# Third attention's key, value and query products in plain fp32, and the quantised feed-forward's scaling moved to VectorE

### What does this kernel compute?

```python
# quantised feed-forward, on layernorm(x)
row_scales = max(abs(W), axis=1) / 127
Wq = clip(round(W / row_scales[:, None]), -127, 127)
Xc = clip(Xf, calib_min, calib_max)
col_scales = (max(Xc, axis=1) - min(Xc, axis=1)) / 255      # 1.0 where 0
col_zps = round(-128 - min(Xc, axis=1) / col_scales)
Xq = clip(round(Xc / col_scales[:, None]) + col_zps[:, None], -128, 127)
acc = Xq @ Wq.T - col_zps[:, None] * sum(Wq, axis=1)[None, :]
x = x + acc * col_scales[:, None] * row_scales[None, :] + bias
# third attention: 32 query heads of 16, 8 key and value heads
q = layernorm(x) @ Wq;  k = ctx @ Wk;  v = ctx @ Wv          # 512 -> 512, 128, 128
x = x + softmax(q k^T / 4) v @ Wo                             # keys of the same batch
```

### What does the change do?

The projections of keys, values and queries take the fp32 weights and the fp32 turned context (or turned rows) as they are, with one matmul in place of three; no high or low parts are made of them. They are loaded straight into tiles of their own (`wkv`, `ct`, `wq`), and only the two selection matrices still go through the staging tile; `rows`, for the turned rows of all eight tiles, takes the place of `ct` in memory. VectorE takes the feed-forward's product from PSUM and multiplies it by both scales in one instruction (`take`); ScalarE's and GpSimd's steps for it go. The order of work on each engine is changed to match: keys and values of the first half come ahead of the first feed-forward tile on TensorE and ScalarE, and GpSimd's adding of the bias waits for steps of VectorE's clipping. The stacking still uses the two parts of each projection. The core of the diff:

```diff
-        hi = sbuf(nc, part, "a2_hi", [P, NC, HT], F32R)
-        lo = sbuf(nc, part, "a2_lo", [P, NC, HT], F32R)
-        w_hi = sbuf(nc, part, "a2_w_hi", [P, NC * D], F32R)
-        w_lo = sbuf(nc, part, "a2_w_lo", [P, NC * D], F32R)
+        wkv = sbuf(nc, part, "a2_wkv", [P, NC, 2 * A2_KVD])
+        with ExitStack() as first:
+            ct = [sbuf(nc, first, f"a2_ct{h}", [P, NC, HT]) for h in range(HALVES)]
+        rows = sbuf(nc, part, "a2_rows", [P, NC, T])
+        wq = sbuf(nc, part, "a2_wq", [P, NC, D])
...
-        pieces = [(dram["a2_wkv"], w_hi[:, 0:A2_RAW], w_lo[:, 0:A2_RAW]),
-                  (ct[0][:, 0:A2_RAW], flat(hi, 0, 2), flat(lo, 0, 2)),
-                  (ct[0][:, A2_RAW:], flat(hi, 2, NC), flat(lo, 2, NC)),
-                  (dram["a2_sel_k"], sel_k[:, :, :, :].rearrange("p a b c -> p (a b c)"), None),
-                  (dram["a2_sel_q"], sel_q[:, :, :, :].rearrange("p a b c -> p (a b c)"), None),
-                  (ct[1][:, 0:A2_RAW], flat(hi, 0, 2), flat(lo, 0, 2)),
-                  (ct[1][:, A2_RAW:], flat(hi, 2, NC), flat(lo, 2, NC)),
-                  (wq[:, 0:A2_RAW], w_hi[:, 0:A2_RAW], w_lo[:, 0:A2_RAW]),
-                  (wq[:, A2_RAW:], w_hi[:, A2_RAW:], w_lo[:, A2_RAW:])]
+        pieces = [(dram["a2_sel_k"], sel_k[:, :, :, :].rearrange("p a b c -> p (a b c)"), None),
+                  (dram["a2_sel_q"], sel_q[:, :, :, :].rearrange("p a b c -> p (a b c)"), None)]
...
+                sp.dma_start(chunked(wkv[:, :, :]), dram["a2_wkv"]).then_inc(wkv_loaded, 16)
+                sp.dma_start(chunked(ct[0][:, :, :]), ct_dram[0]).then_inc(ct_loaded[0], 16)
...
+                sp.dma_start(chunked(ct[1][:, :, :]), ct_dram[1]).then_inc(ct_loaded[1], 16)
+                sp.dma_start(chunked(wq[:, :, :]), wq_dram).then_inc(wq_loaded, 16)
...
-                def scale_y(b):
-                    pool.wait_ge(y_taken, b + 1)
-                    pool.tensor_tensor(y[:, b % 3, :], y[:, b % 3, :], row_scale[:, :], ALU.mult)\
-                        .then_inc(y_ready, 1)
...
-                weights.split_lo(pool, [WKV, CT0A, CT0B, SELK, SELQ])
+                weights.split_lo(pool, [SELK, SELQ])
...
+                pool.wait_ge(clipped, 2)
...
+                pool.wait_ge(clipped, 3)
...
-                for b in range(HB):
+                for b in range(B):
+                    if b < 5:
+                        pool.wait_ge(clipped, b + 4)
+                    if b == HB + 1:
+                        pool.wait_ge(xn_ready, HB)
...
-                    scale_y(b)
-                    if b == 1:
-                        weights.split_lo(pool, [CT1A])
-                    if b == 2:
-                        weights.split_lo(pool, [CT1B])
-                    if b >= 1:
+                    if 1 <= b <= HB:
...
-                ahead.scale(pool, HB - 1)
-                weights.split_lo(pool, [WQA, WQB])
...
-                    add_bias(b)
-                    scale_y(b)
-                    if b > HB:
-                        ahead.scale(pool, b - 1)
-                ahead.scale(pool, B - 1)
+                    ahead.scale(pool, b)
...
-                def take_product(b):
-                    act.wait_ge(y_done, b + 1)
-                    if b >= 3:
-                        act.wait_ge(x_ready, b - 2)
-                    act.mul(y[:, b % 3, :], ps[:, Y_BANK, :], cs[:, b:b + 1]).then_inc(y_taken, 1)
...
-                    if b == HB:
-                        act.wait_ge(proj_done, K_JOBS + Q_JOBS)
...
-                    act.copy(columns(hi, b), turned_bank(b)).then_inc(hi_ready, 1)
+                    act.copy(columns(rows, b), turned_bank(b)).then_inc(hi_ready, 1)
...
                     centre(b)
-                weights.split_hi(act, [WKV, CT0A, CT0B])
                 act.wait_ge(rs_spread, 1)
...
                 weights.split_hi(act, [SELK, SELQ])
+                part_of(0)
+                values(0)
                 act.wait_ge(wide_ones, 2)
...
                 whole(1)
-                part_of(0)
-                take_product(0)
+                part_of(1)
                 take_x(1)
                 whole(2)
-                take_product(1)
                 take_x(2)
                 whole(3)
-                values(0)
-                weights.split_hi(act, [CT1A, CT1B])
-                take_product(2)
                 take_x(3)
                 key_stacks(0)
-                take_product(3)
-                part_of(1)
                 values(1)
-                weights.split_hi(act, [WQA, WQB])
                 key_stacks(1)
...
                     whole(b)
-                    if b > HB:
-                        take_product(b - 1)
                     take_x(b)
-                take_product(B - 1)
                 for n in range(K_JOBS, len(jobs)):
...
+                def take(b):
+                    dve.wait_ge(y_done, b + 1)
+                    dve.scalar_tensor_tensor(out=y[:, b % 3, :], in0=ps[:, Y_BANK, :], scalar=cs[:, b:b + 1],
+                                             in1=row_scale[:, :], op0=ALU.mult, op1=ALU.mult).then_inc(y_ready, 1)
...
-                def turned_lo(b):
-                    dve.wait_ge(hi_ready, b + 1)
-                    dve.tensor_tensor(columns(lo, b), turned_bank(b), columns(hi, b).bitcast(F32),
-                                      ALU.subtract).then_inc(lo_ready, 1)
...
+                bounds(0)
...
-                    bounds(b - 1)
-                bounds(HB - 1)
+                    bounds(b)
...
+                quantise(0)
+                quantise(1)
+                part_of(0)
+                quantise(2)
+                quantise(3)
+                part_of(1)
...
-                    quantise(b)
-                part_of(0)
-                clip(HB)
-                for b in range(HB):
+                    clip(b + HB)
+                    bounds(b + HB)
+                    take(b)
...
-                    if b + 1 < HB:
-                        clip(b + HB + 1)
-                    bounds(b + HB)
-                    if b == 2:
-                        part_of(1)
...
-                        turned_lo(b - 1)
-                turned_lo(HB - 1)
+                        take(HB + b - 1)
...
+                take(B - 1)
...
-                        pe.wait_ge(lo_ready, b - 1)
+                        pe.wait_ge(hi_ready, b - 1)
...
+                    bank, w = ps[:, PROJ_BANK + n % 2, :], slice(m * P, (m + 1) * P)
...
-                        weights.wait(pe, CT1B if half else CT0B)
+                        if half == 0:
+                            pe.wait_ge(wkv_loaded, 16)
+                        pe.wait_ge(ct_loaded[half], 16)
+                        for c in range(NC):
+                            mm = pe.matmul(bank, wkv[:, c, w], ct[half][:, c, :], start=c == 0, stop=c == NC - 1)
...
-                        weights.wait(pe, WQB)
-                        pe.wait_ge(lo_ready, HB * (half + 1))
-                    w = slice(m * P, (m + 1) * P)
-                    for c in range(NC):
-                        w_parts = (wkv_hi[:, c, w], wkv_lo[:, c, w]) if kind == "k" else (wq_hi[:, c, w], wq_lo[:, c, w])
-                        mm = matmul_split(pe, ps[:, PROJ_BANK + n % 2, :], *w_parts, hi[:, c, :], lo[:, c, :],
-                                          c == 0, c == NC - 1)
+                        pe.wait_ge(wq_loaded, 16)
+                        pe.wait_ge(hi_ready, HB * (half + 1))
+                        for c in range(NC):
+                            mm = pe.matmul(bank, wq[:, c, w], rows[:, c, half * HT:(half + 1) * HT], start=c == 0,
+                                           stop=c == NC - 1)
...
-                        rows = slice(i * P, (i + 1) * P)
+                        rows_i = slice(i * P, (i + 1) * P)
...
-                            mm = matmul_split(pe, ps[:, half, i * A2_KVD:(i + 1) * A2_KVD],
-                                              hi[:, c, rows], lo[:, c, rows],
-                                              wkv_hi[:, c, A2_KVD:], wkv_lo[:, c, A2_KVD:],
-                                              c == 0, c == NC - 1)
+                            mm = pe.matmul(ps[:, half, i * A2_KVD:(i + 1) * A2_KVD], ct[half][:, c, rows_i],
+                                           wkv[:, c, A2_KVD:], start=c == 0, stop=c == NC - 1)
...
+                project(0)
+                values(0, range(HB))
                 turn_x(0)
-                project(0)
+                project(1)
                 turn_x(1)
                 product(0)
-                values(0, range(0, 2))
+                values(1, range(0, 2))
                 turn_x(2)
                 product(1)
-                values(0, range(2, HB))
+                values(1, range(2, HB))
                 turn_x(3)
...
                 product(3)
-                project(1)
-                values(1, range(HB))
                 stacks(1)
```

(24 more changed lines are left out.)

### What does the profiler show before the change?

How to read it: one execution, slowest core, us unless ns; L and a number is a source line. 1 busy time by engine, 2 the same in 40 slices (tenths; PEclk the granted TensorE clock), 3 DMA queues, 4 the chain that set the end, 5 groups by cost and what they waited for, 6 DMA issues and landing times. The chain is left out here.

```text
span 1123.9 us, 15082 instructions
## 1 busy us (share of the span) xinstructions
PE 955.4 (85%) x5008; PEld 628.4 (56%) x5011; DVE 728.9 (65%) x1186; ACT 470.0 (42%) x687; POOL 394.7 (35%) x367
## 2 busy tenths in 40 slices
PE   4888785999999999999873788899987698769997
PEld 2555542655766666664443555444454455447886
DVE  5676647396778687874867974477745788445434
ACT  2454432324656566662244442344411465345130
POOL 5344212205657566752224650200001122138431
PEclk8998855999999999999886888899988899979999
DMA  8000103134978967646312110000002200022000
GB/s 312 1 2 1 57 1 107 69 132 158 336 270 301 371 213 275 212 179 215 113 48 94 38 38 0 20 1 1 1 1 84 112 2 1 1 85 84 20 20 38
DMA packets 33421, 112.70 MB, mean 100 GB/s; under 512 B 4352, under 2 KB 4672, under 8 KB 30656
## 3 DMA queue, kind: packets, MB, share of 16 engines
q1 hardware_dynamic: 25824, 87.08, 21.3%
q0 software_dynamic: 7520, 24.65, 6.4%
HBM read 132.69 MB, written 16.78 MB: 133 GB/s over the span
## 5 line engine op out<-in xcount | busy, mean ns | idle before, releaser
L1208 POOL DMA_INDIRECT f_picks<-f_turn_xn,f_target x47 | 112.5, 2394 | 75.1 <-ACT f_turn_xn L1097 74.8
L1624 PE MATMUL banks<-f_t_dn,f_z 128*128 128x512 f32 x188 | 88.5, 593 | 0.6 <-issue 0.6
L1352 DVE TENSOR_TENSOR f_gu_lo<-f_t_gu,f_gu_hi 128x2048 fp32r<-128x2048 f32 x24 | 55.1, 2297 | 15.1 <-ACT f_gu_hi L1083 12.8
L1352 DVE TENSOR_TENSOR f_xn_lo<-f_t_gu,f_xn_hi 128x2048 fp32r<-128x2048 f32 x23 | 52.7, 2292 | 15.9 <-ACT f_xn_hi L1083 15.9
L1202 POOL DMA_INDIRECT f_turn_xn<-f_xn_rows,f_token x47 | 47.5, 1011 | 43.8 <-DVE f_token L1346 18.7
L106 POOL TENSOR_TENSOR a_ahead_var_eps<-mean_var,eps 128x1 f32<-128x1 f32 x16 | 3.0, 189 | 166.8 <-DVE mean_var L102 166.8
L2349 ACT ACTIVATE a_e<-banks 128x1024 f32<-128x1024 f32 x32 | 32.7, 1023 | 51.8 <-PE banks L2448 51.7
L1090 ACT ACTIVATE f_sil<-banks 128x256 f32<-128x256 f32 x47 | 18.0, 384 | 78.4 <-PE banks L255 78.4
L1083 ACT CAST f_gu_hi<-f_t_gu 128x2048 fp32r x24 | 45.7, 1905 | 10.7 <-DMA f_t_gu<-in_f_gu 8.5
L1083 ACT CAST f_xn_hi<-f_t_gu 128x2048 fp32r x23 | 43.7, 1901 | 11.8 <-DMA f_t_gu<-in_f_gu 9.3
L164 PE MATMUL banks<-ident,f_turn_xn 128*128 128x128 f32 x96 | 21.6, 380 | 31.4 <-DVE f_turn_xn L172 31.4
(11 more groups left out here) (427 smaller groups left out, 2717.0 us busy)
## 6 DMA issues: line engine op xcount, KB each, us to landing
f_t_gu<-in_f_gu SPq DMA_DIRECT2D x47, 1024.0 KB
f_t_dn<-in_f_dn SPq DMA_DIRECT2D x47, 512.0 KB, 4.5
f_t_gu<-f_picks SPq DMA_DIRECT2D x8, 1024.0 KB, 5.2
f_xn_rows<-f_turn_xn SPq DMA_DIRECT2D x9, 256.0 KB, 2.3
x_res<-in_x SPq DMA_DIRECT2D x8, 256.0 KB, 8.4
a_ctx<-in_ctx SPq DMA_DIRECT2D x2, 1024.0 KB, 13.7
a_out_mask<-in_mask SPq DMA_DIRECT2D x1, 2048.0 KB, 15.9
a_ct<-in_ctx_turned SPq DMA_DIRECT2D x4, 512.0 KB, 8.2
```

Source lines behind the costliest of these rows:

```text
L1208: pool.indirect_dma_start(dram["f0_picks_flat"], bass.IndirectOffsetOnAxis(ap=target[:, t:t + 1], axis=0), t_y[:, t % F0_BUFS, :], None).t ...
L1352: dve.tensor_tensor(t_gu_lo[t % 2], t_gu[:, bass.ds(i, 1), :, :].rearrange("p i c n -> p (i c n)"), t_gu_hi[t % 2].bitcast(F32), ALU.subtr ...
L1624: mm = pe.matmul(ps[:, TY_BANK + t % 2, :], t_zt[:, t % 2, c, :], t_dn[:, t % F0_BUFS, c, :], start=c == 0, stop=c == F0_IC - 1)
```

### What were the times without the change?

| | us |
|---|---|
| median of 3 runs | 1129.82 |
| lowest to highest | 1122.65 to 1133.71 |
| the profiled execution's own time | 1125.67 |
| span of its profile | 1123.9 |
| busy: PE, DVE, ACT, POOL | 955.4, 728.9, 470.0, 394.7 |

### What did the forecast say?

The prediction took VectorE, slowed by GpSimd's company, to bound the first half after a front waiting on staged loads, then TensorE the query jobs; 17 + 3 + 8 + 2 = 30 us gave 1100 us, between 1087 and 1115 us.

### What happened to the run time?

New time over old: 0.9897, so faster.

The changed kernel takes 1112.98 us (median of 4 runs, 1107.23 to 1117.82) beside 1126.72 us (4 runs, one more than in the table before): a ratio of 0.9897, 95% interval 0.9859 to 0.9936. It is faster, by 1.0%, but 1100 us was forecast: the medians lie 13.7 us apart, not 30, and the time is inside the range near its upper end. Measured again later, the same two kernels gave 0.9898 (0.9866 to 0.9930). The profiled execution took 1114.85 us.

What follows compares the result with a forecast made beforehand.

Steps and rivals of the forecast that it cites:

- the front of the stage and the first half: Up to the second half's tiles: they begin near 628 in place of 645, with GpSimd's low parts gone; 17 us gained.
- the second half: The second half's own feed-forward: about 3 us gained, as VectorE loses most of GpSimd's company.
- the query products: Eight query jobs of four products, TensorE bound: 32 triples at a gain of 0.25 us are 8 us.
- the last turnings: Turning of the last four tiles: low parts leave the path, about 2 us gained.
- the price of a plain fp32 product: Query jobs on TensorE: a plain matmul costs 0.47 us at most, three split ones 0.72.
- the prediction's worst case: Feed-forward product's one PSUM bank: held for VectorE's take, TensorE idles, drops to half clock, pays double; time 1143 us.
- the front: Ahead of the first feed-forward tile: unstaged loads no longer wait for low parts, first quantised tile about 7 us earlier.
- the relief from GpSimd: VectorE's steps beside GpSimd: without most of that company they shorten; about 3 us in the second half's feed-forward.

### Why was the prediction wrong?

The forecast was 30 us: 17 in the front of the stage and the first half, 3 in the second half, 8 in the query products, 2 in the last turnings. The stage gave 13.7 us in the profiles, in the same order 14.1, -1.0, -1.3 and 1.8.

**The step that failed: the price of a plain fp32 product.** The prediction took "four plain fp32 matmuls" to have cost 1.88 us, from a row that gathered four records, and so 0.47 us each against 0.72 for three split ones. Those four records were two matmuls: the loop at that line issues two a tile, and the profile's page counted 188 records for 47 tiles. In the changed kernel a projection of four plain products occupied TensorE for 3.43 us, where twelve split matmuls had taken 2.73, and a query job came every 6.16 us in place of 5.46. Over eight jobs that is 5.6 us lost where 8 were to be won. With the query products alone split again the period went back to 5.47 us, which settles the price. The Trainium skill, FP8 and Floating Point Precision, section TensorE Precision Notes, says that true fp32 takes four passes through the array; the trace agrees, with 0.86 us for a plain product against 0.23 for one fp32r matmul of the same 512 columns. The same misreading is in the prediction's worst case: its 34 us for forty plain matmuls at half clock is what forty take at full clock (40 x 0.86), and its 1143 us isn't worked out from rows.

**What hid part of that loss.** In the kernel before, nine of the first job's twelve split matmuls and all twelve of the fifth's ran at half clock, 0.43 us apart; in the profile of the changed kernel both stretches of query jobs were granted the full clock (1.00, before 0.92 and 0.90). So those stretches came out only 1.0 and 0.3 us longer, and not 2.8 each. That was luck, and it isn't steady: in the second profile of the changed kernel the first two jobs, too, ran partly at half clock.

**The front and the first half: 17 us forecast, 14.1 measured; right in kind.** The main cause of the measured gain is that GpSimd no longer makes low parts. In the kernel before, with GpSimd's subtractions cut from 1024 columns to 16, the time fell to 0.9913 of the old one, 9.8 us, and its stage by 9.1 us; the whole change gives 0.9897 and 13.7 us. The two don't gain in all the same places, so these figures are no share. In the first half, from the first turned tile of the feed-forward to the second half's first, the old kernel took 38.2 us, the one with short low parts 33.6, and the changed one 28.4. With the changed kernel's scaling put back on ScalarE and GpSimd this stretch took 30.0 us. So by these single profiles low parts alone are worth 4.6 us of the 9.8, the moved scaling 1.6, and the remaining 3.5 fall to the plain products and the new order of work, which no run separates. Part of what the order does is in the trace: in the old kernel TensorE came to the second half's first tile 3.1 us after VectorE had it ready, and in the changed kernel it was there early and waited.

Most of what the low parts cost there is VectorE's chain of four tiles, 25.1 us in the old kernel and 21.3 with short low parts: the same steps, and no wait in either, so company on GpSimd made them longer. Contention is shown by itself: in the changed kernel, three spare subtractions on GpSimd that nobody reads, set beside the clipping, stretched a step of VectorE with two tensors from SBUF from 0.69 to 1.65 us and its chain of four tiles from 20.9 to 24.2 us. Three others, set beside reductions and a read of PSUM, left those steps as they were, and the chain took 21.8. A fourth, ahead of that chain, stretched a step with two small tensors from SBUF from 0.16 to 1.52 us. The Trainium skill, SBUF — State Buffer, section Who interferes with whom, says that a VectorE instruction with two inputs in SBUF contends with a GpSimd instruction that reads SBUF, and one with a single such input, outside the two-port modes, doesn't; both runs agree. The other part is waits, such as TensorE's 3.48 us for the low part of the context; how the rest of the gain divides between the two was not measured.

**In the front, 7 us were forecast and 4.4 measured.** The selection matrix was cast at 594.5 in place of 605.8, but then two others set the first tile: VectorE's quantised tile was ready at 601.3, and ScalarE turned to it at 602.6, after the values of the first half that the new order puts ahead. With short low parts alone the first tile came no earlier (24.3 us into the stage, 24.5 before), but two clears that this kernel adds on GpSimd had put off ScalarE's first step by 3.5 us. From that step to the first tile it took 20.0 us, the old kernel 23.6 and the changed one 19.2: so by this run the low parts, for which the staged loads waited, account for 3.7 of the 4.4 us.

**The second half: 3 us forecast, 1.0 lost.** The prediction counted the relief from GpSimd and not the take's place in VectorE's queue. With the scaling back on ScalarE and GpSimd this stretch took 12.7 us, against 14.3 and 16.7 with the take on VectorE; the whole kernel's time (0.9896, interval 0.9822 to 0.9971) doesn't resolve that. The relief itself is there: with short low parts in the old kernel the stretch took 11.1 us in place of 13.3, at a granted clock of 0.96 in place of 0.74. The prediction named the take as its strongest way to the other side, as a PSUM bank held while TensorE idles at double price. What the trace shows is the next tile's normalising behind the take on VectorE, for which TensorE waited 0.87 us; it was a matter of 1.6 to 4.0 us.

**The last turnings: 2 us forecast, 1.8 measured.** Right, and for the reason given: with the query products split again, and so their low parts back on VectorE, the turnings took 5.7 us where the changed kernel run beside it took 3.3.

### What carries over to other kernels?

Count the records of a row against the calls in the source before a unit price is taken from it: 188 records for 47 tiles of two matmuls said that each was two, and the sign of a term hung on it. Low parts cost more where they are made than where they are multiplied: at 512 columns three fp32r matmuls were cheaper on TensorE than one plain fp32 product (0.68 against 0.86 us), and the plain one still broke even or better, since GpSimd and VectorE were spared the splitting. At 128 columns the plain product was the cheaper one on TensorE as well (0.22 against 0.33 us). Where GpSimd must work beside a VectorE that sets the pace, put it beside reductions and steps that read PSUM. A single tensor from SBUF isn't enough: the quantising step, which has one, took 2.52 us beside a GpSimd subtraction and 0.49 without.

### What did the runs show of the hardware that was not expected?

- A plain fp32 matmul of 512 columns is two records in the trace, and its cost runs on behind them: the next fp32r matmul kept TensorE for 0.63 us in place of 0.23.
- GpSimd's company is a matter of place, not of amount: three subtractions of 1.7 us beside the clipping cost VectorE 3.3 us; three of 1.8 us beside reductions and a read of PSUM came with 0.9 us, of which 0.7 were an addition beside GpSimd's adding of the bias.
- A GpSimd instruction that only writes held VectorE too: a step on 128x8 elements took 4.27 us in place of 0.79 beside two clears of 128x2048, and ended with them.
- TensorE's clock stood at either level at the same place: the second key product took 3.65 us in both profiles of the changed kernel, where the engine had idled 1.3 and 1.8 us shortly before, 6.48 us with the query products split, where it had idled 2.8 us, and 5.35 us with spare work on GpSimd beside the reductions, where it had idled 3.5 us. The length of the pause alone doesn't settle it: with the spare work beside the clipping it had idled 3.2 us, and the product took 3.65.
